# Moving the load of the third context behind the key copies of the first item in a two-layer cross-attention

## The diff under test

The load of item 2 is issued after the twelve key copies of item 0 instead of ahead of them, in both layers. In layer 0 the vector engine takes the statistics of item 2 after the first two low keys of item 1 instead of before them. In step 0 GpSimd expands the queries of item 1 last instead of first, and in layer 0 normalises item 2 first.

```diff
     def gpsimd_step(pool, b, u, first, kind):
-        if kind != "last":
+        if kind != "last" and not first:
             expand_queries(pool, b + 1, 1 - u, first)
         if kind == "full":
+            if first and layer == 0:
+                normalise(pool, b + 2, u, False)
             block_queries(pool, b + 2, u, False)
-            if layer == 0:
+            if first:
+                expand_queries(pool, b + 1, 1 - u, first)
+            elif layer == 0:
                 normalise(pool, b + 2, u, False)
...
             copy_queries(sp, 0, 0, True)
+            copy_keys(sp, 0, 0, True)
             if layer == 0:
                 sp.wait_ge(m["normed"], 1)
                 load(sp, 2, 0)
             else:
                 load_after_transposes(sp, 2, 0)
-            copy_keys(sp, 0, 0, True)
             copy_queries(sp, 1, 1, True)
...
             maxima_rows(dve, 0, 0, True)
+            low_keys(dve, 1, 0, False)
+            low_keys(dve, 1, 1, False)
             if layer == 0:
                 row_statistics(dve, 2, 0, range(NT))
-            low_keys(dve, 1, 0, False)
-            low_keys(dve, 1, 1, False)
```

## What the kernel has to compute

```
# layer 0 (after self-attention; a feed-forward branch is added later)
xq = layernorm(result, ln2);  xs = layernorm(src, ln2)
k2, v2 = split(xs @ ed_wkv);  q2 = xq @ ed_wq
result += merge(softmax(q2 @ k2.T * 128 ** -0.5) @ v2) @ ed_wproj + ed_bproj
# layer 1
q_ = q @ Wq + bq;  k_ = k @ Wk + bk;  v_ = v @ Wv + bv      # k = v = the raw context
attn = softmax(q_ @ k_.T / sqrt(8))
out = layernorm(q + merge(attn @ v_) @ Wo + bo)
```

## The kernel as it stood

| | |
|---|---|
| time, median of 3 runs | 1841.54 us (1840.18 to 1842.33) |
| time of the profiled execution | 1840.95 us |
| its span | 1839.2 us |
| PE, PEld busy | 1684.8 us (92%), 1352.6 us (74%) |
| DVE, ACT, POOL busy | 1321.5 us (72%), 1149.9 us (63%), 628.7 us (34%) |

### Profiler output for the unedited kernel

How to read it: one execution, slowest core, us unless ns; L and a number is a source line. 1 busy time by engine, 2 the same in 40 slices (tenths; PEclk the granted TensorE clock), 3 DMA queues, 4 the chain that set the end, 5 groups by cost and what they waited for, 6 DMA issues and landing times. The chain is left out here.

```text
span 1839.2 us, 57224 instructions
## 1 busy us (share of the span) xinstructions
PE 1684.8 (92%) x20868; PEld 1352.6 (74%) x20868; DVE 1321.5 (72%) x3011; ACT 1149.9 (63%) x1501; POOL 628.7 (34%) x577
## 2 busy tenths in 40 slices
PE   4688779999999999999997689999999999999994
PEld 4544457878888888888885468888888888888873
DVE  3566477888888888888873457777777777777755
ACT  2255566666666666666665546666666666666662
POOL 1377554545555555555520211111111111111103
PEclk9899989999999999999999789999999999999998
DMA  3000055565555555555550256666666666666630
GB/s 92 1 0 0 1 116 141 128 144 139 139 138 139 138 139 139 138 140 140 137 109 12 72 131 141 138 138 139 138 139 138 139 140 138 139 139 141 131 67 21
DMA packets 92241, 206.97 MB, mean 113 GB/s; under 512 B 53532, under 2 KB 59452, under 8 KB 92156
## 3 DMA queue, kind: packets, MB, share of 16 engines
q1 hardware_dynamic: 90188, 204.85, 50.1%
q10 hardware_dynamic: 1968, 0.96, 0.2%
HBM read 51.83 MB, written 0.92 MB: 29 GB/s over the span
## 5 line engine op out<-in xcount | busy, mean ns | idle before, releaser
L987 DVE TENSOR_REDUCE c_part_max<-ps 128x1 f32<-128x500 f32 x1344 | 828.0, 670 | 242.0 <-PE ps L1100 232.6
L1020 ACT ACTIVATE c_probs<-ps 125x896 f32<-125x896 f32 x768 | 700.8, 917 | 218.4 <-PE ps L1124 137.2
L1124 PEld LDWEIGHTS ps<-c_q_op,c_k_op 103*125 103x125 f32 x3072 | 429.6, 189 | 152.5 <-issue 65.2
L1100 PE MATMUL ps<-c_k_hi,c_q_blk 128*128 128x500 f32 x1344 | 503.2, 444 | 3.9 <-DVE c_k_lo L978 1.5
L1124 PE MATMUL ps<-c_q_op,c_k_op 103*125 103x224 f32 x3072 | 482.0, 286 | 26.2 <-issue 12.8
L936 POOL TENSOR_TENSOR c_q_op<-c_q_parts,quad_mask 96x224 fp32r<-96x224 f32 x256 | 135.3, 558 | 891.4 <-DMA c_q_parts<-oT_all 672.3
L1140 PE MATMUL ps<-c_probs,c_v_op 125*32 125x168 f32 (+1 forms) x12288 | 324.3, 262 | 0.0
L1140 PEld LDWEIGHTS ps<-c_probs,c_v_op 125*32 125x32 f32 x12288 | 284.5, 111 | 43.3 <-ACT c_probs L1020 14.8
L1100 PEld LDWEIGHTS ps<-c_k_hi,c_q_blk 128*128 128x128 f32 x1344 | 226.2, 190 | 77.6 <-DVE c_part_max L987 52.8
L1081 PE MATMUL ps<-c_ctxT,wk 128*128 128x500 f32 x384 | 199.1, 604 | 0.5 <-ACT c_ctxT L1027 0.5
L1112 PE MATMUL ps<-wv,c_ctxT 128*125 128x128 f32 x1536 | 193.6, 276 | 0.0
(11 more groups left out here) (141 smaller groups left out, 1368.8 us busy)
## 6 DMA issues: line engine op xcount, KB each, us to landing
c_k_op<-c_k_hi SPq DMA_DIRECT2D x512, 187.5 KB, 5.4
c_raw<-in_ctx_dram SPq DMA_DIRECT2D x64, 750.0 KB
c_k_op<-c_k_lo SPq DMA_DIRECT2D x256, 187.5 KB, 5.3
c_q_parts<-q_hi SPq DMA_DIRECT2D x512, 7.0 KB
c_q_parts<-oT_all SPq DMA_DIRECT2D x256, 7.0 KB
x_all<-in_x_dram SPq DMA_DIRECT2D x1, 896.0 KB, 6.2
out_dram<-p_yb SPq DMA_DIRECT2D x8, 112.0 KB, 1.8
w<-in_L_xattn_ff_w_dram ACTq DMA_DIRECT2D x1, 256.0 KB, 6.7
```

Source lines behind the costliest of these rows:

```text
L987: nc.vector.tensor_reduce(part_max[:, i // 3, i % 3:i % 3 + 1], ps[:, 4 + i % 3, 0:JB], AX.X, ALU.max).then_inc(m["max_done"], 1)
L1020: nc.scalar.activation(probs[(NT * u + n) % NB][:, :].rearrange("p (a n) -> p a n", a=2), ps[0:JP, 2 * k:2 * k + 2, 0:2 * GT], ACT.Exp).th ...
L1100: nc.tensor.matmul(ps[:, 4 + a, 0:JB], rows, k_hi[:, JB * a:JB * a + JB], start=True, stop=True).then_inc(m["max_scored"], 1)
L1124: mm = nc.tensor.matmul(ps[0:JP, 2 * k + g // 2, GT * (g % 2):GT * (g % 2) + GT], k_op[u][:, g, JP * n:JP * n + JP], q_op[u][:, g, :, :].r ...
```

## Timing with the edit

The edit hardly moved the run time (+0.29%).

The changed kernel takes 1845.62 us (median of 11 runs, 1843.26 to 1850.63) against 1839.85 us before (11 runs, 1836.35 to 1842.33): a ratio of 1.0029, 95% interval [1.0019, 1.0039]. It is slower by 0.29%. The profiled execution took 1844.11 us.

The account below looks back on a forecast made before the run. PE was taken to be nearly full in the steps after each layer's prologue, so prologue gains or losses stay to the end. Terms -6 + 1 + 2 = -3, and -1 for the clock, gave about -4 us: 1837.5 us, between 1833 and 1842.

Parts of the forecast that it names:

- The first scores of the second layer start 6.0 us earlier, behind the maxima: Second layer's start: item 0's key copies land by 1064, scores at about 1064.85 instead of 1070.87, 6.0 us less.
- the 0.64 us assumed: Second layer's start: gap expected between row of maxima and first scores, 0.64 us, as the first layer shows.
- The load, now in front of item 1's copies, may take back 1 us: Second layer: the load of item 2, moved ahead of item 1's key copies, may take back 1 of the 6.0 us.
- The sum: Both layers' starts and the clock: -6 + 1 + 2 = -3, and -1 for the clock, about -4 us.
- the rival: Both layers: two loads, 5.6 us each, hit item 1's copies; second gives back 5 us, first loses 5; slower 0.12.
- The clock returns sooner, 1 us: Second layer's start: the shorter gap in PE should bring the clock back sooner, -1 us.
- The first layer loses 2 us: First layer: statistics hold up item 1's low keys and maxima about 2 us, key copies land behind two loads; 2 us charged.
- The strongest way to a slower end: Both loads, 5.6 us each, delay item 1's copies in both layers: second gives back 5 us, first costs 5; 1845 us; slower 0.12.

## Review

### Why the prediction was wrong

The forecast was 1837.5 us, 4 us faster; the kernel became slower by 0.29%, 1845.62 us. The main cause: in the second layer the load of item 2 now stands together with that of item 3 ahead of item 1's key copies, the twelve transfers for which item 1's scores wait. They stand there on the third of the DMA engines that such a load uses, and PE waits 7.33 us for the copies at the end of step 0, in which item 0 is scored. With the change in the second layer alone the kernel took 1845.72 us against 1841.95 us (ratio 1.0022, interval 1.0002 to 1.0042); in the first layer alone it took 1841.99 us (0.9999, 0.9983 to 1.0016).

- "The first scores of the second layer start 6.0 us earlier, behind the maxima": right. They started at 1065.26 instead of 1070.87, 5.6 us earlier, and 1.31 us behind the maxima instead of the 0.64 us assumed. Item 1's maxima then came 8.29 us sooner after item 0's.
- "The load, now in front of item 1's copies, may take back 1 us": this is the step that failed, by its size. The next step took 32.86 us instead of 22.85, 10.0 us back. The sum charged the moved load alone; the load of item 3, which stands there too, was in the rival and not in the sum. With the change in the second layer and the load of item 3 put behind item 1's copies as well, the wait at that place was gone, item 2 came 45.29 us after item 0 instead of 55.40, and the time was 1838.70 us against 1840.85 us. With every load cut into 112 and 13 partitions the wait fell to 0.53 us and the changed kernel took 1831.96 us.
- Behind the wrong size lies a missed bound. I moved one transfer and asked only who had waited for it. Before, the transfers of the second layer's start hardly paused: the DMA share was 0.27 or more in every 2 us from 1035 to 1089. The load of item 2 used the stretch from 1045 to 1049, in which no key copies exist yet (share 0.34). Moved, it leaves that stretch nearly empty (0.11) and runs where the copies and the next load press. Item 1's copies were done by about 1089 before (share 0.08 from there on) and landed at 1092.32 after, although they were issued 6.3 us earlier (1068.98 instead of 1075.29). That the empty stretch is what delays them is read from the windows; no run put the load back into it while keeping the rest.
- "The clock returns sooner, 1 us": right at the place meant, but outdone one step later. The shorter gap in PE before the first scores left the granted clock at 1.00 from 1069 to 1073, where it had been 0.55. The new gap behind step 0 then brought it to 0.58 and 0.50 (1.2 of 2.4 GHz) between 1089 and 1097. From the first score of item 1 to item 2's maxima took 24.29 us (1093.95 to 1118.24) where it was 21.50 (1095.27 to 1116.77).
- "The first layer loses 2 us": no loss shows in the first layer alone. The statistics did move, from 260.98 to 265.51, and item 1's copies were issued at 268.65 instead of 266.10. Both orders wait for these copies at the end of step 0 (2.80 us before, 1.50 after), which by my reading hides most of the hold. Two loads stand ahead of them here as well, but that of item 2 had landed by 265.51, before the copies were issued. ACT was released 19.33 us after the first copy was issued, against 19.18 us before. With the loads cut the hold appears: 2.3 us by item 5. There the change still costs 5.4 us (1831.96 us with it, 1826.55 us without it), and the rest of that stays open.
- The strongest way to a slower end was named with nearly the right time, 1845 us, and its mechanism, two loads ahead of item 1's copies, was the one that acted. But it put the loss into the first layer, 5 us, and left the second 1 us ahead. The first layer shows no loss and the second loses about 4 us, so that the time fits is luck.

How large the second layer's loss is stays somewhat open. The traced pair gives 1.3 us by item 4 (101.04 against 99.73), but another execution of the same second layer as before took 94.14, so the traces put the loss anywhere between 1 and 7 us. The runs give 0.22% or 4 us with the interval above.

The trace before held a sign of it: a load that runs alone at a DMA share of 0.34, with 137 GB/s. That bandwidth was not what limited it shows with the loads cut, at 303 GB/s. The Trainium skill, "DMA: Bandwidth & Descriptors", section "Why a DMA increments its semaphore by 16 and not by 1", states that a transfer runs on the largest number of engines up to 16 that divides the sizes of the outermost dimension, above 1, of both its sides. An estimate worked out from that is 5 engines for 125 partitions and 16 for 112. The traces agree: 0.34 is about 5 of 16, and with 112 and 13 partitions the share was 1.03.

### What to carry to other kernels

Before a transfer is moved out of one wait's way, follow the queue it joins to the next wait, and count every transfer that then stands ahead of that wait, not the moved one alone. Look also at what the stretch it leaves was worth: here 4 us at a share of 0.34 became nearly empty. Read the DMA share of a lone transfer; where it is well below 1, try cutting the transfer so that it uses more engines. Here that took 1841.95 us to 1826.55 us, more than any place of the load in the queue gave. Where the start of a loop is concerned, use a per-item ruler over several executions, since a single trace may be off by more than the effect.

### What the runs showed of the hardware

- A load of 750 KB over 125 partitions ran at 137 GB/s with a DMA share of 0.34; cut into 112 and 13 partitions, the loads ran at 303 GB/s with a share of 1.03.
- The same second-layer code reached item 2's maxima 53.65 us after item 0's in one execution and 48.04 in another.
- In the executions before and after, the steps beyond item 4 take 22.81 to 22.87 us in either layer (the last one 22.6), except for one step in each that waits for key copies: 24.46 us before, 24.95 us after. Neither of the two executions with cut loads shows such a step, but nor do two of the three others with whole loads.
